# Triangular inverse by one engine in place, and a Gram product with one stationary operand

**Profiler page.** How to read it: one execution, slowest core, us unless ns; L and a number is a source line. 1 busy time by engine, 2 the same in 40 slices (tenths; PEclk the granted TensorE clock), 3 DMA queues, 4 the chain that set the end, 5 groups by cost and what they waited for, 6 DMA issues and landing times.

```text
span 3689.2 us, 82059 instructions
## 1 busy us (share of the span) xinstructions
PE 2882.7 (78%) x35840; PEld 2132.1 (58%) x35840; DVE 2083.6 (56%) x4592; ACT 1155.8 (31%) x2228; POOL 662.0 (18%) x682
## 2 busy tenths in 40 slices
PE   3358869977996988699779877995888639999990
PEld 3245557545744764575457446744644538888880
DVE  4445776686669567956776686669345730000004
ACT  0212353135324422532353235324213512222210
POOL 0222400430051026004300420051001000000006
PEclk8667978988797979688877978896879769999995
DMA  2122201310021121112101311211110025555545
GB/s 83 24 58 47 52 2 42 77 34 34 33 57 31 42 50 47 16 42 64 47 2 53 70 30 42 42 41 25 41 35 24 2 100 190 196 192 198 190 160 170
DMA packets 230022, 247.56 MB, mean 67 GB/s; under 512 B 147360, under 2 KB 187168, under 8 KB 227360
## 3 DMA queue, kind: packets, MB, share of 16 engines
q1 hardware_dynamic: 223520, 225.54, 21.0%
q0 software_dynamic: 6144, 16.79, 1.4%
HBM read 196.15 MB, written 46.14 MB: 66 GB/s over the span
## 4 chain that ended last, share of the span: by engine, by line
PE 60%; DVE 18%; ACT 7%; POOL 4%; issue 4%; DMA 1%; SPq 0%; POOLq 0%; DVEq 0%
PE banks L1859 17%; PE banks L2375 7%; PE banks L2394 7%; PE banks L2093 4%; PE banks L2187 2%; PE banks L2192 2%; POOL arena L1746 2%; PE banks L1869 2%; PE banks L1986 2%; POOL arena L1799 2%; PE banks L1991 2%; PE banks L2167 2%; PE banks L1996 2%; PE banks L2059 1%; PE banks L1965 1%
## 5 line engine op out<-in xcount | busy, mean ns | idle before, releaser
L1746 POOL TENSOR_TENSOR arena<-arena 128x1 f32<-128x1 f32 (+30 forms) x496 | 444.4, 926 | 725.2 <-DMA arena<-n_d 434.1
L1776 POOL DMA_INDIRECT h_d<-h_tok,pos_now x64 | 66.2, 1034 | 1552.3 <-DVE pos_now L1611 1535.2
L2167 PE MATMUL banks<-arena 32*32 32x64 f32 (+2 forms) x6144 | 208.9, 318 | 168.2 <-DVE arena L1511 89.7
L1178 DVE TENSOR_REDUCE arena<-arena 128x1 f32<-128x1 f32 (+30 forms) x496 | 243.1, 502 | 163.0 <-POOL arena L1746 158.3
L1859 PE MATMUL banks<-hT,ring 128*128 128x512 f32 x640 | 315.4, 645 | 7.9 <-DVE arena L1322 7.4
L2167 PE MATMUL banks<-arena,xn 32*32 32x64 f32 (+2 forms) x6144 | 193.2, 315 | 161.3 <-DVE xn L1511 117.1
L2167 PEld LDWEIGHTS banks<-arena 32*32 32x32 f32 (+2 forms) x6144 | 186.0, 195 | 208.8 <-DVE arena L1511 114.6
L2167 PEld LDWEIGHTS banks<-arena,xn 32*32 32x32 f32 (+2 forms) x6144 | 177.5, 192 | 181.6 <-DVE xn L1511 130.2
L2375 PE MATMUL banks<-arena 128*128 128x256 f32 x1248 | 276.8, 380 | 0.0
L2394 PE MATMUL banks<-arena 128*128 128x256 f32 x1248 | 275.7, 379 | 0.0
L1030 ACT ACTIVATE arena<-banks,arena 128x256 f32<-128x256 f32 x312 | 131.0, 471 | 456.3 <-PE banks L2375 456.3
(11 more groups left out here) (351 smaller groups left out, 5315.6 us busy)
## 6 DMA issues: line engine op xcount, KB each, us to landing
arena<-in_w_ring SPq DMA_DIRECT2D x78, 1024.0 KB, 5.0
ring<-in_w_ring SPq DMA_DIRECT2D x104, 512.0 KB, 4.7
arena<-h_d SPq DMA_DIRECT2D x39, 256.0 KB, 5.3
y_d<-arena SPq DMA_DIRECT2D x39, 256.0 KB, 5.8
n_d<-NA SPq DMA_DIRECT2D x8, 1024.0 KB, 3.8
arena<-n_d SPq DMA_DIRECT2D x16, 512.0 KB, 7.9
u_d<-arena SPq DMA_DIRECT2D x8, 1024.0 KB, 4.6
NA<-u_d SPq DMA_DIRECT2D x32, 256.0 KB, 6.3
```

What stands on the lines that cost most here:

```text
L1178: dve.tensor_reduce(Usub[:, c, 0:t, t], part, AX.X, ALU.add).then_inc(*up(sub_sum, me))
L1746: pool.tensor_tensor(part, Usub[:, c, 0:t, 0:t], Nsub[:, c, t, 0:t].unsqueeze(1).to_broadcast([P, t, t]), ALU.mult)\
L2167: i_ = mm(bank[4 * hg + h][keys, b * width:(b + 1) * width], K2[rows_, r, b, keys], q, start=(r == 0), stop=(r == 1), skip_group_check=True)
```

**Old kernel.**

| quantity | value |
|---|---|
| time, median of 3 runs | 3686.67 us (3678.49 to 3700.28) |
| span of the profiled execution (no time beside it) | 3689.2 us |
| TensorE matmul busy | 2882.7 us (78%) |
| VectorE busy | 2083.6 us (56%) |
| ScalarE busy | 1155.8 us (31%) |
| GpSimd busy | 662.0 us (18%) |
| GpSimd products of the inverse, L1746 | 496 instructions, 444.4 us, 926 ns each |
| VectorE sums of the inverse, L1178 | 496 instructions, 243.1 us, 502 ns each |
| share of the chain that ended last | PE 60%, DVE 18%, ACT 7%, POOL 4%, issue 4%, DMA 1% |

**Reference program.**

```python
def step(S, inp):
    q_t, k_t, v_t, b_t = inp
    pred = jnp.einsum('bhk,bhkv->bhv', k_t, S)
    S = S + b_t[..., None, None] * (k_t[..., None] * (v_t - pred)[..., None, :])
    o_t = jnp.einsum('bhk,bhkv->bhv', q_t, S)
    return (S, o_t)
```

**Patch.** The inverse is now built in place in `Usub`, into which the masked Gram is loaded directly (the other operand is stationary, and the mask keeps the other side of the diagonal). Row s is spread outward: each step forms the products of column s above the diagonal with row s to its right (both matrices in one instruction) and then adds them to the rest of the rows above. That makes 61 instructions for a turn, 30 multiplications, 30 additions and one memset, each waiting for the one before it. GpSimd does them all; in turn -1, VectorE does them all. GpSimd's memsets of the score buffers come after the inverse.

The Gram takes the scaled keys (`KpT`) as stationary operand for both halves, so that one matmul of 128 columns replaces two of 64 (128 instead of 256 in a turn). The moving keys are now the unscaled ones; ScalarE spreads them by head parity (four activations, `spread_keys`) behind the queries, where it used to spread the scaled keys out of PSUM in `take_scaled_keys`.

```diff
@@ -70,10 +70,9 @@
 LOADS = EXPERT_AT + len(EXPERT_LOADS)
 CH = 32
+SUB_STEPS = 2 * (CH - 2) + 1
 ARENA = 22544
 NCH = SEG // CH
-SUB_STEPS = (1, 8, 13, 16, 18, 20, 22, 24, 26)
-SUB_LATE = 29
 DOWN_BANKS = (6, 7, 4, 5)
 EARLY = B - 1
 GRAM_BANKS = [(4, 5, 2, 3), (6, 7, 0, 1)]
...
@@ -229,9 +228,15 @@
         oT, _ = carve(11264, [P, KC, B, SEG])
         Osq, _ = carve(18456, [P, KC, B, HC, HD0])
         q_norm, _ = carve(20088, [P, KC, B, HC])
-        Nsub, _ = carve(14000, [P, 2, CH, CH])
-        sub_prod, _ = carve(16048, [P, 2, CH * CH])
+        sub_prod, _ = carve(16048, [P, 2 * (CH // 2 - 1) * (CH // 2)])
         Usub, _ = carve(20480, [P, 2, CH, CH])
+
+        def sub_operands(s):
+
+            n = CH - 1 - s
+            part = sub_prod[:, 0:2 * s * n].rearrange("p (c j t) -> p c j t", c=2, j=s)
+            return (part, Usub[:, :, 0:s, s:s + 1].to_broadcast([P, 2, s, n]),
+                    Usub[:, :, s:s + 1, s + 1:].to_broadcast([P, 2, s, n]), Usub[:, :, 0:s, s + 1:])
         o = 0
         hid0, o = carve(o, [P, TILES0, B, SEG])
...
@@ -415,7 +419,7 @@
         px_ok = signal("px_ok", pre=6)
         beta_ok = signal("beta_ok", pre=1)
         sq_ok = signal("sq_ok", pre=4)
-        par_ok = signal("par_ok", pre=4)
+        par_ok = signal("par_ok", pre=8)
         k_tok_ok = signal("k_tok_ok", pre=2)
         v_tok_ok = signal("v_tok_ok", pre=2)
         kpT_ok = signal("kpT_ok", pre=2)
...
@@ -573,13 +577,13 @@
                     sp.wait_ge(*at(n_out, 16))
                     for half in range(2):
                         src = n_d[2 * half:2 * half + 2].rearrange("c s g t -> g (c s) t")
-                        sp.dma_start(Nsub[64 * half:64 * half + 64].rearrange("p c s t -> p (c s) t"), src)\
+                        sp.dma_start(Usub[64 * half:64 * half + 64].rearrange("p c s t -> p (c s) t"), src)\
                             .then_inc(*up16(n_in))
                 if rest:
                     for n in range(SLOTS, EXPERT_AT):
                         load(n)
                 if nxt:
-                    sp.wait_ge(*at(sub_ok, 1))
+                    sp.wait_ge(*(at(sub_step, SUB_STEPS) if rest else (sub_first.handle, SUB_STEPS)))
                     sp.dma_start(u_d.rearrange("a g c s t -> (a g) (c s t)"),
                                  Usub.rearrange("p c s t -> p (c s t)")).then_inc(*up16(u_out))
                     sp.wait_ge(*at(u_out, 16))
...
@@ -765,14 +769,18 @@
                             act.activation(EXP[:, 2 + e, k], Qc[:, k], ACT.Copy, scale=parity[:, e:e + 1])\
                                 .then_inc(*up(par_ok, me))
+                def spread_keys():
+
+                    for e in range(2):
+                        for k in range(KC):
+                            act.activation(EXP[:, e, k], Kc[:, k], ACT.Copy, scale=parity[:, e:e + 1])\
+                                .then_inc(*up(par_ok, me))
+
                 def take_scaled_keys(k):
                     act.wait_ge(*at(kpT_mm, k + 1))
-                    act.activation(KpT[:, k].rearrange("p b t -> p (b t)"), bank[2 + k][:, :], ACT.Copy)
-                    for e in range(2):
-                        ins_ = act.activation(EXP[:, e, k].rearrange("p b t -> p (b t)"), bank[2 + k][:, :], ACT.Copy,
-                                              scale=parity[:, e:e + 1])
-                    ins_.then_inc(*up(kpT_ok, me))
+                    act.activation(KpT[:, k].rearrange("p b t -> p (b t)"), bank[2 + k][:, :], ACT.Copy)\
+                        .then_inc(*up(kpT_ok, me))
                 def take_rows(j):
...
@@ -992,6 +1000,7 @@
                 if pre:
                     query_root()
                     spread_queries()
+                    spread_keys()
                 if nxt:
                     act.wait_ge(*at(az_mm, 1))
                     for k in range(KC):
...
@@ -1092,7 +1099,7 @@
             once(dve.tensor_scalar(region[:, :], tile_no[:, 0:E1], float(REGION), None, ALU.mult))
             once(dve.tensor_scalar(step16[:, :], tile_no[:, 0:16], float(T1), None, ALU.mult))
             dve.wait_ge(numbered.handle, 2 + NCH)
-            once(dve.tensor_scalar(causal[:, 0], near[:, :], 0.0, -1.0, ALU.is_lt, ALU.mult))
+            once(dve.tensor_scalar(causal[:, 0], near[:, :], 0.0, -1.0, ALU.is_gt, ALU.mult))
             once(dve.tensor_scalar(causal[:, 1], near[:, :], 0.0, None, ALU.is_ge))
             for e in range(2):
                 once(dve.tensor_reduce(parity[:, e:e + 1], const("ones16")[:, HD0 * e:P:2 * HD0], AX.X, ALU.add))
...
@@ -1169,13 +1176,17 @@
                 def flat4(v):
                     return v.rearrange("p k b h -> p (k b h)")
-                def substitute(first, end):
-
-                    for t in range(first, end):
-                        for c in range(2):
-                            part = sub_prod[:, c, 0:t * t].rearrange("p (j s) -> p j s", s=t)
-                            dve.wait_ge(*at(sub_mul, 2 * (t - 1) + c + 1))
-                            dve.tensor_reduce(Usub[:, c, 0:t, t], part, AX.X, ALU.add).then_inc(*up(sub_sum, me))
+                def substitute():
+
+                    dve.wait_ge(*at(n_in, n_in.nxt))
+                    dve.memset(Usub.rearrange("p c s t -> p c (s t)")[:, :, 0:CH * CH:CH + 1], 1.0)\
+                       .then_inc(*up(sub_first, me))
+                    for s in range(1, CH - 1):
+                        part, column, line, rest_ = sub_operands(s)
+                        settle()
+                        dve.tensor_tensor(part, column, line, ALU.mult).then_inc(*up(sub_first, me))
+                        settle()
+                        dve.tensor_tensor(rest_, rest_, part, ALU.add).then_inc(*up(sub_first, me))
                     settle()
                 def chunk_rows(c):
...
@@ -1348,12 +1359,8 @@
                     dve.wait_ge(*at(comb_tr, 1))
                     dve.tensor_copy(combT[:, :, :].rearrange("p b t -> p (b t)"), bank[6][0:E0, :])\
                        .then_inc(*up(comb_copied, me))
-                    if nxt:
-                        dve.wait_ge(*at(n_in, n_in.nxt))
                     for i in range(SHARED_TILES, TILES0):
                         hidden_tile(i)
-                        if nxt and i + 1 < TILES0:
-                            substitute(*SUB_STEPS[i - SHARED_TILES:i - SHARED_TILES + 2])
                     def down_residual(b):
                         dve.wait_ge(*at(res, 2 + b + 1))
...
@@ -1378,16 +1385,12 @@
                                                      ALU.subtract, ALU.mult)
                         ins_.then_inc(*up(xn_ok, me))
-                    if nxt:
-                        substitute(SUB_STEPS[-2], SUB_STEPS[-1])
-                    down_residual(0)
-                    for b in range(1, EARLY):
+                    settle()
+                    for b in range(EARLY):
                         down_residual(b)
                     down_norm(0, EARLY, 0)
                     down_residual(EARLY)
                     down_norm(EARLY, B, 1)
-                    if nxt:
-                        substitute(SUB_STEPS[-1], SUB_LATE)
                     flat = "p r b t -> p r (b t)"
...
@@ -1462,9 +1465,6 @@
                         dve.wait_ge(*at(q_neg, hg + 1))
                         step(dve.tensor_tensor(t1[:, :, :], q2, twice(TT[:, 0, 0:NT]), ALU.mult))
                         step(dve.tensor_tensor(t2[:, :, :], Q3[:, 0:2].rearrange(flat), twice(TT[:, 1, 0:NT]), ALU.mult))
-                        if nxt and hg == 0:
-                            substitute(SUB_LATE, CH)
-                            dve.sem_inc(*up(sub_ok))
                         dve.wait_ge(*at(scored, hg + 1))
                         step(dve.tensor_tensor(q2, t1[:, :, :], t2[:, :, :], ALU.add))
                         dve.tensor_scalar(Q3[:, 0], Q3[:, 2], -1.0, None, ALU.mult).then_inc(*up(q_ready, me))
...
@@ -1520,9 +1520,7 @@
                     layer_norm(3)
                 elif nxt:
                     next_norm()
-                    dve.wait_ge(*at(n_in, n_in.nxt))
-                    substitute(1, CH)
-                    dve.sem_inc(*up(sub_ok))
+                    substitute()
                 elif pre:
                     next_norm()
...
@@ -1736,32 +1734,28 @@
                     s = last[me]
                     pool.wait_ge(s.handle, s.count)
-                def products(first, end):
-
-                    for t in range(first, end):
-                        for c in range(2):
-                            if t > 1:
-                                pool.wait_ge(*at(sub_sum, 2 * (t - 2) + c + 1))
-                            part = sub_prod[:, c, 0:t * t].rearrange("p (j s) -> p j s", s=t)
-                            pool.tensor_tensor(part, Usub[:, c, 0:t, 0:t],
-                                               Nsub[:, c, t, 0:t].unsqueeze(1).to_broadcast([P, t, t]), ALU.mult)\
-                                .then_inc(*up(sub_mul, me))
-
```

(44 more changed lines are left out.)

**Effect.** Run time went down by 0.79%.

The changed kernel took 3657.26 us (median of 4 runs, 3649.13 to 3663.81), the kernel before 3685.24 us beside it (median of 4). The ratio is 0.9921, with a 95% interval of 0.99 to 0.9943. The profiled execution took 3662.58 us and spans 3660.8 us, 28.4 us less than the span before.

The account below looks back on a forecast made before the run. Expert tiles ahead of the scan were taken as TensorE-bound, with turn -1, scan start and turn end on the path; -24 - 21 + 17 - 3 + 4 = -27 us gave 3660 us, 3628 to 3688 with 8 chances in 10.

Parts of the forecast that it names:

- Inverse of turn -1: Prologue turn -1, nothing hiding the inverse: VectorE alone takes 32 us instead of about 56 us, 24 us less, once.
- Start of the scan: VectorE no longer stops for the inverse's last columns: near 3 us less in each of seven turns, 21 us.
- the second wait: Scan start: second group of heads waits for matmuls ending at 445.63 us, VectorE starting at 448.5 us; near 3 us left.
- Four more activations ahead of the squares: End of a turn: spreading activations before the output norm's squares cost 2.5 us in each of seven turns, 17 us.
- Gram: Gram's matmuls lie mostly behind the residual: under 1 us gained a turn, taken as 3 us in all.
- Blocking of VectorE by GpSimd: Beside the norms after the down projection, GpSimd's unbroken work blocks VectorE shortly: 0.5 us a turn, 4 us more.
- The strongest way to the other side, 3715 us,: GpSimd's in-place steps at twice the estimated rate delay the scan's memsets 6 us and more in seven turns, beside spreading's 17.

**Why the prediction was right.**

The forecast was 3660 us, 27 us less; 3657.26 us was measured, 28 us less than before. **The main cause is turn -1, where nothing runs beside the inverse.** VectorE alone makes it in 32.4 us where the two engines took 56.2 us by turns, and with that and faster transfers the way from the stored Gram to the stored inverse is 25.8 us shorter. With this part alone put into the kernel before, the time fell from 3682.81 to 3666.7 us. With GpSimd making the inverse of that turn in the changed kernel, it rose to 3676.44 us. The masked Gram is stored 7.8 us sooner in that turn, and 4.1 us are lost after the inverse, so that turn -1 is 29.5 us shorter in all, about the whole difference. In the seven turns after it the gain at the scan (21.0 us) and the loss by ScalarE's order (18.6 us) nearly cancel.

- **Inverse of turn -1, forecast 24 us less.** Measured 23.8 us (56.2 to 32.4). The estimate of 19,840 elements at VectorE's rate plus 0.18 us for each of 60 instructions gave 32 us, and the trace has 32.4 us. The reason is the rate: an addition of 480 elements takes 0.66 us on VectorE, and the same instruction of GpSimd in turn 0 takes 1.11 to 1.20 us. GpSimd's whole inverse took 53.9 us in turn -1, 1.66 times as long. The Trainium skill, GPSIMD Engine Reference, section 3.1, has GpSimd's tensor_tensor addition of 2048 float32 elements 1.96 times as slow as VectorE's; the trace shows less than that at 480 elements, 1.7 to 1.8 for the addition. The forecast had no term for the transfer ahead of it, from the store of the masked Gram to the first instruction of the inverse: 14.4 us before, 12.4 us in the changed kernel (12.2 to 12.9 us in all four kernels that load it straight into the inverse's buffer, 14.2 us in the other one that does not). Why it is shorter stays open.
- **Start of the scan, forecast 3 us less in each of seven turns, 21 us.** The last columns of the inverse no longer stand in VectorE's queue there. Measured 21.0 us in seven turns (22.5 to 23.7 us in three variants that also have the new inverse in turns 0 to 6; 1.7 us more in the kernel where only turn -1 has it). VectorE comes to the first masked score 4.6 to 7.7 us sooner in a turn, and 3.2 to 3.7 us of that is given back at the wait for the second group of heads. Forecasting from the second wait instead of the first was right; that the size came out owes much to chance. The forecast took VectorE's lateness at the second group from turn 0 (2.9 us after the matmuls had ended) for every turn. In the kernel before it is 0.1 to 3.9 us, 14.1 us in the seven turns, and 0.8 us are left: 13.3 us gained. The other 8 us were not forecast: the second group's matmuls themselves end sooner, because a stop of TensorE among them is shorter, 2.0 us on average where it was 3.2 us.
- **Four more activations ahead of the squares, forecast 17 us more.** They take 2.54 us in a turn. From the first product with the inverse to the squares, the changed kernel was about 3 us slower in turn -1 and 18.6 us in turns 0 to 5; turn 6, which spreads no keys, is as it was. The changed kernel with GpSimd in turn -1 has the same activations and lost 16.2 us there in all. With the activations put behind the copies of the scaled keys, that stretch was at the time of the kernel before (+0.5 us), and the kernel took 3646.06 us. The mechanism stands; the size, 16 to 22 us, differs from the forecast by the few us by which such stretches vary between executions.
- **Gram, forecast 3 us less in all, under 1 us a turn.** This term was mis-sized. The reasoning that the matmuls lie behind the residual holds in turns 0 to 6: two kernels that differ in the Gram's form nearly alone are 2.4 us apart there. In turn -1 there is no residual, and VectorE waited while TensorE got through 512 matmul records in 13.8 us (256 in 5.8 us now): the masked Gram is stored 7.8 us sooner. With the Gram of before put back, this gain was gone (-0.3 us), yet the kernel took 3647.39 us, since the early activations went with it. So the Gram's part of the change costs more than it brings.
- **Blocking of VectorE by GpSimd, forecast 4 us more.** It became less, not more. Set against the same instructions with nothing beside them, VectorE's instructions beside GpSimd's products and memsets took about 41 us longer in the kernel before and about 9 us longer in the changed one, summed over the trace (an estimate from its records; what of it lies on the path is not shown). The longest of them, the tensor_scalar at the start of the scan, fell from 3.5 us on average to 0.43 us. GpSimd's inverse ended at 363.3 us in turn 0 and not, as forecast from its average rate, some 62 us after its start; it took 54.1 us. The last norm before the scan begins after that, and of it only a tensor_scalar of 0.41 us took longer, 0.75 us beside a memset of 0.95 us.
- **The strongest way to the other side, 3715 us,** needed an inverse of over 90 us on GpSimd. It did not come: the first memset after it waited 7.15 us for VectorE. (6 us more in each of seven turns in place of the gain at the scan, with the other terms as forecast, add up to 3723 us and not to 3715 us.)

That the total came within 3 us owes something to chance: the Gram brought about 5 us more than forecast, the transfers 2 us that it had no term for, the 4 us of blocking did not show, the activations cost about 5 us more, the gain at the scan is made up of 13 us that were reasoned and 8 us that were not, the stretch before the root of the query norms in turn -2 was 2.7 us slower, and other stretches differ by +4.4 and -3.6 us. Between the six traces (of the kernel before, the changed one and four variants) the start alone varies by 4 us (118.99 to 122.98 us at the same instruction). In turn 7 and the last stage four of the five new traces are 2.4 to 4.0 us shorter than the one before, and the one with the keys spread late is not; what makes this stays open.

**What to carry to other kernels.**

Look first for the turn in which a piece of work has nothing to hide behind. Here one prologue turn gave the whole net gain, most of it by giving the chain of small dependent steps to the faster engine, while 242 us less of VectorE's busy time and an earlier inverse brought the seven full turns 21 us, all at one wait. Read such a wait in every turn before multiplying it: the 2.9 us of turn 0 were 2.0 us on average. When work is moved from one place of an engine's queue to another, look at what stands behind its new place: four activations put ahead of the output norm cost 2.5 us or more a turn, and nothing behind the copies of the scaled keys.

**What the runs showed of the hardware.**

- **Blocking depends on the kind of instruction.** In the kernel before, VectorE's tensor_scalar of 512 elements took 4.25 us beside GpSimd's memsets and 0.43 us without them (2.5 to 4.25 us in the seven turns), and its tensor_tensor of 512 elements took 2.39 us in each of seven turns (0.69 us elsewhere) while GpSimd multiplied. Beside a memset (416.42 us in the changed kernel) a tensor_tensor of 1024 elements kept its 1.22 us, as in all 35 such cases of the two traces. The Trainium skill, SBUF — State Buffer, section "Who interferes with whom", says that a VectorE instruction in a two-port mode, which tensor_scalar can enter, is shut out by a GpSimd instruction that was issued first for the whole of that instruction, and that one with two SBUF inputs contends only with a GpSimd instruction that reads SBUF. The trace agrees in all three cases on what is blocked by what. The 4.25 us are longer than one instruction of GpSimd: they end at 444.77 us, after a memset that ended at 442.75 us and the next one, which ended at 444.49 us.

Timeline of the kernel before, VectorE beside GpSimd's products at the end of the planes in turn 0:

```profile
406.04 1.79 DVE L1449 TENSOR_TENSOR arena<-arena 128x1024 f32<-128x1024 f32 x1 [3.79 <-ACT arena L825]
407.87 2.39 DVE L1450 TENSOR_TENSOR arena<-arena 128x512 f32<-128x512 f32 x1
```

- **TensorE stops for about 2 us in long runs of small matmuls with nothing to wait for, while instructions are transferred.** At level 0 of the scan it stops after 221 of 256 records in turn 0, for 2.08 us before and 2.19 us after the change; in every turn all six kernels stop once in this group, at the same record of it. Of the 97 stops between 1.5 and 2.5 us in runs of one matmul line in the six traces, each has a transfer of 16 KB on the instruction queue (q8 of the profile's page) that starts between 1.4 us before and 0.1 us after the stop; for other places in such runs a transfer lies as near in about a third. TensorE goes on 2.2 to 3.0 us after the transfer's start. So it most likely waits for its instructions; no run here tests it. The profile's pages have 282 such transfers before and 266 after the change, 16 fewer, for 4096 fewer records of TensorE (matmuls and weight loads).
- **These stops are longer while the inverse goes through HBM.** In the kernel before and in the one with the new inverse in turn -1 alone, the inverse is stored 1.5 to 3.8 us ahead of the stop at level 0, and that stop lasts 2.1 to 4.3 us (14 turns, 3.3 us on average). In the four kernels with the new inverse in turns 0 to 6 the store lies some 50 us earlier, and the stop lasts 1.6 to 2.5 us (28 turns, 2.0 us on average). In the longest of them, 3.6 to 4.3 us in the kernel before, the instructions' transfer starts only 1.3 to 1.8 us into the stop, and TensorE again goes on 2.2 to 2.5 us after its start. That the inverse's transfers hold it up is the likely reason and is not shown by a run of its own.

Timeline in turn 2: the store of the inverse and the stop in the kernel before, and the stop in the changed kernel.

```profile
1125.16 0.33 SPq L583 DMA_DIRECT2D u_d<-arena  x1
...
1131.41 0.69 PE L2167 MATMUL banks<-arena,xn 32*32 32x64 f32 x45 [3.92 <-issue]
```

```profile
1110.10 0.69 PE L2157 MATMUL banks<-arena,xn 32*32 32x64 f32 x45 [2.00 <-issue]
```
